# The words of a choice turned by VectorE and sent by column in a fused attention and expert kernel

## The diff under test

`choice` is now 32 words wide and is cleared once at the start; the 8 words of a token stand in its first columns, with the indices in the order tile, expert. VectorE turns it in blocks of 32 by 32 into `choice_t`, so that word c of the tokens 32a to 32a+31 lies in partition 32a+c. Four DMAs write 8 partitions of 128 bytes each to DRAM, where the row now has all tokens of word 0, then all of word 1, and so on. The readers of `chosen` take the row in that order. A spacer takes the old place of `choice`, and the new tiles lie behind all others.

```diff
-        choice = sb("choice", [P, CHOICE])
+        sb("spacer_front", [P, CHOICE])
...
+        choice, choice_t = sb("choice", [P, SQUARE]), sb("choice_t", [P, SQUARE])
+        choice_index, choice_gap = choice[:, 0:INDICES // 2].bitcast(BF16), choice[:, INDICES // 2:CHOICE]
...
         def chosen_index(k):
-            words = chosen[:].bitcast(BF16).rearrange("q (p c) -> q c p", c=2 * CHOICE)
-            return words[:, k * TILES:(k + 1) * TILES, :]
+            words = chosen[:].bitcast(BF16).rearrange("q (c p k) -> q c p k", c=CHOICE, k=TOP)
+            return words[:, 0:TILES, :, k]
 
         def chosen_gap():
-            return chosen[:].rearrange("q (p c) -> q c p", c=CHOICE)[:, INDICES // 2:, :]
+            return chosen[:, INDICES // 2 * P:]
...
             def spread_choice(n):
-                sp.wait_ge(choice_done.sem, choice_done.of(n))
-                sp.dma_start(choice_dram[n % 2].rearrange("(p c) -> p c", c=CHOICE), choice[:])\
-                    .then_inc(choice_out.sem, 16)
+                sp.wait_ge(choice_turned.sem, choice_turned.of(n))
+                rows_out = choice_dram[n % 2].rearrange("(c a p) -> a c p", c=CHOICE, p=SQUARE)
+                for a in range(P // SQUARE):
+                    sp.dma_start(rows_out[a], choice_t[a * SQUARE:a * SQUARE + CHOICE, :]).then_inc(choice_out.sem, 16)
                 sp.wait_ge(choice_out.sem, choice_out.of(n))
...
-                nc.scalar.activation(tile4(ratio), chosen_gap(), ACT.Exp).then_inc(ratio_done.sem, 1)
+                nc.scalar.activation(ratio[:], chosen_gap(), ACT.Exp).then_inc(ratio_done.sem, 1)
...
+            def turn_choice(n):
+                ve.wait_ge(choice_done.sem, choice_done.of(n))
+                if n > 1:
+                    ve.wait_ge(choice_out.sem, choice_out.of(n - 1))
+                nc.vector.transpose(choice_t[:], choice[:]).then_inc(choice_turned.sem, 1)
...
             mask_ktv(2)
+            turn_choice(1)
             act_step(0, 7)
...
                 act_step(b, 5)
+                turn_choice(b + 1)
                 act_step(b, 6)
...
-                if n > 1:
-                    pool.wait_ge(choice_out.sem, choice_out.of(n - 1))
+                if n == 1:
+                    pool.wait_ge(choice_clear, 1)
+                else:
+                    pool.wait_ge(choice_turned.sem, choice_turned.of(n - 1))
...
-                nc.gpsimd.tensor_copy(choice_index.rearrange("p (k t) -> p t k", k=TOP), top_i[:, :, 0:TOP])\
+                nc.gpsimd.tensor_copy(choice_index.rearrange("p (t k) -> p t k", k=TOP), top_i[:, :, 0:TOP])\
                     .then_inc(choice_done.sem, 1)
...
+            nc.gpsimd.memset(choice[:], 0.0).then_inc(choice_clear, 1)
```

More of the change, by code:

```diff
@@ L45 @@
 CHOICE = INDICES // 2 + TILES
+SQUARE = 32
 WKV, A13, W13, B13, W2A2, B2 = range(6)
@@ L166, in build_program @@
         gap = sb("gap", [P, TILES])
-        choice = sb("choice", [P, CHOICE])
+        sb("spacer_front", [P, CHOICE])
         chosen = sb("chosen", [P, P * CHOICE])
         sb("spacer", [P, 8])
-        choice_index, choice_gap = choice[:, 0:INDICES // 2].bitcast(BF16), choice[:, INDICES // 2:]
         row_expert_sb = sb("row_expert_sb", [P, 1])
@@ L321, in build_program @@
         row_expert_in = sem("row_expert_in")
+        choice_clear = sem("choice_clear")
         choice_done = signal("choice_done", first=0)
-        choice_out = signal("choice_out", 16, first=0)
+        choice_turned = signal("choice_turned", first=0)
+        choice_out = signal("choice_out", 16 * (P // SQUARE), first=0)
         chosen_in = signal("chosen_in", 16, first=0)
```

## The program it belongs to

```python
# x: (32, 128, 128); ctx: (32, 128, 128); 16 heads of 8; 8 experts of rank 16, top 2
xn = layernorm(x)
scores = einsum('bhqk,bhsk->bhqs', q, k) / sqrt(8)          # no softmax over the keys
out = softmax(einsum('bhqs,bhsk->bhqk', scores, v), axis=-1)  # softmax over the 8 values
x = x + heads(out) @ wo.T + wo_b
t = rmsnorm(layernorm(x)) * norm_w
topw, topi = top_k(softmax(t @ gate_w.T), 2)
topw = topw / sum(topw)
h1 = t @ w1.T + 2 * (t @ a1[e].T) @ b1[e].T                 # for each expert e
h3 = t @ w3.T + 2 * (t @ a3[e].T) @ b3[e].T
act = silu(h1) * h3
out_e = act @ w2.T + 2 * (act @ a2[e].T) @ b2[e].T
x = x + sum over the two chosen experts of topw * out_e
```

## Where the time went without the edit

| | before |
|---|---|
| median of 3 runs | 297.06 us (296.85 to 297.09) |
| the profiled execution, its time | 298.02 us |
| the profiled execution, its span | 296.2 us |
| TensorE matmul busy | 287.9 us (97%) |
| VectorE busy | 224.1 us (76%) |
| ScalarE busy | 187.2 us (63%) |
| GpSimd busy | 180.6 us (61%) |
| granted TensorE clock | full (1.0) over the whole span |

### One profiled run, no edit

One profiled execution on the slowest core, in us unless ns is written; L12 is line 12 of the kernel. 1 busy time (PEld: TensorE's weight loads), 2 busy tenths in 40 slices (PEclk: granted clock), 3 DMA queues, 4 the chain that ended last, 5 costly groups with the idle time before them and its releaser, 6 DMA issues. The chain is left out here.

```text
span 296.2 us, 4607 instructions
## 1 busy us (share of the span) xinstructions
PE 287.9 (97%) x1531; PEld 240.4 (81%) x1531; DVE 224.1 (76%) x610; ACT 187.2 (63%) x310; POOL 180.6 (61%) x183
## 2 busy tenths in 40 slices
PE   8979999999999999999999999999999999999995
PEld 6757888878888888888888888888788887878884
DVE  3788986995689658894589866895579965796694
ACT  1377967674945966657755869459666558545542
POOL 3285599288980889419990589608982289518400
PEclk9999999999999999999999999999999999999999
DMA  5720020100220020200211011100012001200101
GB/s 150 287 63 10 2 71 1 74 1 8 98 74 0 0 74 35 71 3 0 71 61 49 0 41 67 71 0 2 1 37 73 0 0 38 72 1 0 38 0 35
DMA packets 7225, 12.45 MB, mean 42 GB/s; under 512 B 1825, under 2 KB 3234, under 8 KB 7202
## 3 DMA queue, kind: packets, MB, share of 16 engines
q1 hardware_dynamic: 6768, 11.77, 11.9%
q10 hardware_dynamic: 434, 0.39, 0.4%
HBM read 10.03 MB, written 2.13 MB: 41 GB/s over the span
## 5 line engine op out<-in xcount | busy, mean ns | idle before, releaser
L1017 ACT ACTIVATE silu<-h_ps 128x512 f32<-128x512 f32 x64 | 37.4, 596 | 33.2 <-PE h_ps L642 31.6
L1688 POOL TENSOR_TENSOR um_lo<-umf,um_hi 128x1024 fp32r<-128x1024 f32 x7 | 16.9, 2410 | 60.5 <-ACT um_hi L1009 60.5
L642 PE MATMUL h_ps<-um_hi,b_hi 128*128 128x512 f32 x128 | 51.3, 401 | 0.0
L642 PE MATMUL h_ps<-um_lo,b_hi 128*128 128x512 f32 x128 | 50.3, 393 | 0.5 <-DVE um_lo L1337 0.5
L642 PE MATMUL h_ps<-um_hi,b_lo 128*128 128x512 f32 x128 | 49.9, 390 | 0.0
L1350 DVE TENSOR_TENSOR act_second<-silu,h_ps 128x512 f32<-128x512 f32 x32 | 21.8, 680 | 17.1 <-PE h_ps L642 15.3
L1350 DVE TENSOR_TENSOR act_first<-silu,h_ps 128x512 f32<-128x512 f32 x32 | 21.4, 680 | 15.8 <-ACT silu L1017 12.7
L1710 POOL TENSOR_TENSOR scaled<-act_second,ratio 128x512 f32<-128x512 f32 x23 | 29.7, 1293 | 1.3 <-DVE act_second L1350 1.3
L642 PEld LDWEIGHTS h_ps<-um_lo,b_hi 128*128 128x128 f32 x128 | 24.0, 188 | 7.0 <-DVE um_lo L1337 1.4
L1009 ACT CAST um_hi<-umf 128x1024 fp32r<-128x1024 f32 x14 | 14.7, 1053 | 23.3 <-DVE umf L1331 22.3
L642 PEld LDWEIGHTS h_ps<-um_hi,b_lo 128*128 128x128 f32 x128 | 24.1, 188 | 4.4
(11 more groups left out here) (296 smaller groups left out, 798.5 us busy)
## 6 DMA issues: line engine op xcount, KB each, us to landing
chosen<-choice_dram SPq DMA_DIRECT2D x7, 512.0 KB, 3.7
x_in<-in_x_dram SPq DMA_DIRECT2D x7, 256.0 KB, 2.9
ctx_in<-in_ctx_t_dram SPq DMA_DIRECT2D x7, 256.0 KB, 3.2
out_dram<-y SPq DMA_DIRECT2D x7, 256.0 KB, 2.0
act_second<-in_hidden_w_dram SPq DMA_DIRECT2D x1, 512.0 KB, 4.4
act_second<-in_lora_w_dram SPq DMA_DIRECT2D x1, 512.0 KB, 5.2
v_parts<-in_down_w_dram SPq DMA_DIRECT2D x1, 512.0 KB, 4.4
ctx_in<-in_ctx_t_dram ACTq DMA_DIRECT2D x2, 128.0 KB, 3.1
```

The costliest lines, as they stand in the source:

```text
L642: mm = nc.tensor.matmul((h1_ps, h3_ps)[s][n % 2][:], b13[w][:, s, c * P:(c + 1) * P], um[k][m][:, s, :], start=False, stop=(i == 2), skip_ ...
L1017: nc.scalar.activation(silu[:, n % SILU_RING, :], h1_ps[n % 2][:], ACT.Silu).then_inc(silu_done.sem, 1)
L1688: nc.gpsimd.tensor_tensor(um[1][1][:], umf[1][:], as_f32(um[1][0][:]), ALU.subtract)\
```

## Measured

The edit hardly moved the run time (-0.38%).

| | before | after |
|---|---|---|
| median | 297.33 us (296.85 to 299.23, 14 runs) | 296.48 us (295.86 to 297.23, 14 runs) |
| the profiled execution, time / span | 298.02 / 296.2 us | 295.87 / 294.3 us |
| second mask, a block | 1181 ns | 745 ns |
| first mask, a block | 720 ns | 480 ns |
| Exp of the ratio, a block | 1202 ns | 617 ns |

The kernel is faster: the ratio of after to before is 0.9962, 95% interval 0.995 to 0.9974, or 1.1 us of 297.3 (297.33 x 0.0038), and the medians differ by 0.85 us. That is a small gain, but the interval leaves out 1. In a later comparison, with the unchanged "after" kernel once more, the ratio was 0.9972 (0.9951 to 0.9994).

A forecast was written before the change was run, and what follows sets the result against it. The prediction took TensorE to bound the kernel; -0.3 us at block 7 and +0.2 us at block 1 summed to -0.1 us, about 296.9 us, range 296.2 to 297.9.

The forecast's parts named there:

- TensorE bounds the kernel and waits only twice for the mask path: Whole execution: TensorE waits for `um_lo` only in blocks 1 and 7, 0.5 us in total; savings elsewhere only add slack.
- Second mask from 1.18 to 0.7 us: VectorE's second mask in each block: dense reads shorten it from 1181 ns to 0.7 us, 0.5 us off the mask path.
- First mask can hardly gain: VectorE's first mask in each block: already 0.72 us, so dense reads of `chosen` save almost nothing.
- Block 7 gains its wait of some 0.3 us: Block 7: the row lands before its mask, so TensorE's wait for `um_lo` ends, saving some 0.3 us.
- The transpose at 0.2 us: VectorE, ahead of the sends: turning the choice adds about 0.2 us, priced by the 128x32 copy.
- Four sends at 0.33 us each: After the transpose: the four sends go out one after another at 0.33 us each, adding 1.0 us before the load.
- That loses 0.7 us and regains 0.5, so TensorE waits there about 0.2 us longer.: Block 1: the row lands near 57.6 us, the mask starts at 56.91 today; shorter masks regain 0.5 us.
- If the four sends overlap, block 1 gains as well and the time is 296.4 us: Alternative for the sends: overlapping instead of going one after another, they let block 1 gain too, giving 296.4 us.
- The way to slower that the forecast called strongest: Sends and load take a microsecond longer, stalling TensorE 0.3 us a block, more at block 1: 299 us; slower's chance 0.16.

## Review

### Why the prediction was right and where it missed

The cause of the measured 0.85 us (by the medians) to 1.1 us (by the ratio) is that TensorE no longer waits for `um_lo` at the beginning of block 1 and of block 7, because VectorE makes the masks 0.68 us sooner from a row that it reads densely. In the traces the two waits cost 0.61 and 0.47 us, 1.08 in all. With the dense reads alone, and the old send, the kernel took 296.64 us against 297.63, the same ratio 0.9962 as the whole change. With the transpose and the sends but the old strides it took 298.49. With the old send and dense masks in block 1 and block 7 alone it took 296.35.

- TensorE bounds the kernel and waits only twice for the mask path, so savings elsewhere are slack: right. The five middle blocks kept their slow masks in the kernel just named, and nothing of the gain was missing; in the traces they give at most 0.1 us.
- Second mask from 1.18 to 0.7 us: right, 745 ns. First mask can hardly gain: wrong, 720 to 480 ns. The forecast took the 680 ns of other operations of 512 elements as its measure (they stand in the timeline of before, as in the masking of `ktv`, and not in the rows that it names), but those read fp32, and this one reads a single bf16 input. The mask path gained 0.68 us and not 0.5.
- Block 7 gains its wait of some 0.3 us: right in kind and too small, 0.36 us by the start times (0.59 to 0.23) and 0.47 with the product behind it.
- The transpose at 0.2 us: right, 0.20. Four sends at 0.33 us each: 1.35 us for the four, and 2.24 us from the first send to the load where 2.44 were priced. The load of block 1 landed in 3.3 us where the median of 3.7 was taken.
- **The step that failed** is "That loses 0.7 us and regains 0.5, so TensorE waits there about 0.2 us longer." It put the row of block 1 0.7 us behind the mask that reads it. From the end of the masking of `ktv` to landing 6.35 us were forecast, and the traces show 5.7 (50.32 to 56.0). The missing 0.65 us (0.4 of it the landing, 0.2 the sends) are nearly the whole forecast lateness. The mask did not wait, and block 1 gave its whole wait, 0.50 us by the start times and 0.61 with the product behind it. So the sum was not -0.3 + 0.2 = -0.1 but -0.47 - 0.61 = -1.08 us.
- That the range of 296.2 to 297.9 us held the median of 296.48 is in part luck. The forecast counted from 297.06, the median of three executions, and fourteen gave 297.33; counted from there it would have been 297.2 us.
- "If the four sends overlap, block 1 gains as well and the time is 296.4 us" has nearly the measured time, but not by its condition. The four still went out one after another, 1.35 us for all of them, and the load went out 0.80 us later than behind one send (2.24 against 1.44). Block 1 gained because the landing was 0.4 us shorter than priced and the sends 0.2.
- The way to slower that the forecast called strongest, a late row that stalls the making of `z_lo` and TensorE with it, did not come about in the traces of the change, but it was the right thing to fear. With the transpose and the sends but the old strides, a row that landed in 3.7 us cost TensorE 0.31 us for `z_lo` at block 1. Moving one line, so that the turn of block 1 came 1.3 us later, made the kernel 2.8 us slower (299.45 against 296.63). Its trace, of an execution of 299.84 us, has a stall of 1.95 us for `z_lo` and loses another 1.7 us at half the clock, a fall that most of its executions did not have.

The spans of the two traces differ by 1.9 us, and 0.92 us of that is ahead of block 1. It is no part of the gain that was shown. Places and memset alone gave a ratio of 0.9995 (0.9975 to 1.0016). The record of the clock begins, at its full value, 7.0 us after the start of the span in the trace of before and 4.9 us in that of after, 5.4 in a second one of the same kernel and 4.5 with the places alone; the first four products with `wkv_sb`, the same instructions in all kernels, took 2.08, 1.33, 1.57 and 1.13 us in these four, where such products take 1.03 us later on. Whether the change moves the average start by a tenth or two stays open.

### What to carry to other kernels

Look for the few places where the bounding engine waits, and price a change there alone: here a change that shortens seven blocks paid in two. Read a wait from the start times around it, with the product behind it, as the view gave 0.5 us in total for two waits that cost 1.08. A broadcast row should be laid out for its readers, as one cheap transpose ahead of the send (0.20 us here) took a third to a half off every read. Where a transfer gets longer, find the one block in which it has the least room, price landing by its lowest, median and highest time there, and ask what else stands behind the waiting instruction on its engine: it was `z_lo`, not the mask itself, that stopped TensorE first.

### What the runs showed that was not expected

- In the trace of the kernel whose turn of block 1 comes one operation later, the stall of 1.95 us was followed by nearly as much again: the granted clock, 1.00 before and in the stall, stood at 0.58, 0.50, 0.50 and 0.71 in the four microseconds from 60 us and was back at 1.00 at 64 us. Its mean clock over the execution was 0.994. Three of its twelve executions have 0.994 or less, and so have four of 35 of the kernel before, 1.5 to 1.8 us above their median. The Trainium skill, "TensorE: Matmul & The Clock Gate", section "Part 1: The HAM clock gate", states that a gate halves the clock of 2.4 GHz by how busy TensorE has been; the 0.50 of this trace agrees.
- The same load of 512 KB landed 3.3, 3.7 and 4.4 us after its issue for block 1 in three kernels (after, the transpose and sends with the old strides, and the turn of block 1 one operation later), and between 3.3 and 3.7 us in the other five traces, with nothing else issued from that queue between 50 and 60 us but the choice. The row of block 1 has some 0.2 us of room in the trace of after (`um_lo` ends at 61.92 and its product starts at 62.15). An estimate from these landings is that it is late in some executions of the change; no trace of the change shows one.
- The first four products with `wkv_sb` took 1.13 to 2.08 us in different traces, although the views show a clock of 1.00 there: the record has no entry yet and begins at 4.5 to 7.0 us. The Trainium skill says in the same section that the point where matmuls become fast varies between runs. The traces agree: in the two of the same kernel the record begins at 4.9 and 5.4 us.
- Reading a bf16 tile at 4 bytes from element to element in place of 32 took the one-input mask from 720 to 480 ns and the two-input mask from 1181 to 745 ns; ScalarE's Exp, 4 bytes in place of 32 for fp32, went from 1202 to 617 ns.
